# Attention with fp32r scores for two heads at a time, one in each half of TensorE's rows, and row maxima taken over two PSUM banks and one in turn

### Which function is being tuned?

```python
b, n, c = x.shape                                  # 2, 2048, 256
qkv = (x @ w_qkv + b_qkv).reshape(b, n, 3, H, DH).transpose(2, 0, 3, 1, 4)   # H = DH = 16
q, k, v = (qkv[0], qkv[1], qkv[2])                 # rotary embedding is applied to q and k
scale = 1.0 / jnp.sqrt(jnp.asarray(DH, dtype=x.dtype))
attn = jnp.einsum('bhqd,bhkd->bhqk', q, k) * scale
attn = jax.nn.softmax(attn, axis=-1)
out = jnp.einsum('bhqk,bhkd->bhqd', attn, v)
...
x = x + 0.5 * _L0_ffn_ref(_layernorm(x, axis=-1), ...)   # experts, each token to 2 of 8
x = x + _L0_attn_ref(_layernorm(x, axis=-1), ...)
x = x + 0.5 * _L0_ffn_ref(_layernorm(x, axis=-1), ...)
```

### What was edited?

Two heads form a pair, in rows 0 to 63 and 64 to 127 of the operands. Each q and k value is split into two fp32r parts in place of three bf16 ones, so a head has 48 rows (three products of parts) and, in the scores, two more for the maximum. A unit is now a pair of heads with half of the queries: 32 units of 16 steps, and a step has as many matmuls, maxima and exponentials of the same column counts as before. Successive pM matmuls alternate between the heads, as do the two pS of each exponential. VectorE takes the maxima of banks 0 and 1 with one instruction and those of bank 2 with another, in turn, in each run of 32 scores ten times, and the last two scores one by one. The rows of the maxima go from SBUF to SBUF without HBM between. The projection stage loses the middle part with its subtraction on VectorE and its copy on ScalarE; the subtraction for the low part stays on GpSimd, with an fp32r result.

```diff
+QROWS = 3 * DH
 MROWS = QROWS + PARTS
+SIDE = 64
+PAIRS = NH // 2
+UNITS = 2 * PAIRS
+HT2 = T // 2 // P
 LEAD = 5
-HEADS = 4
-LOADS = 12 * 16
-EARLY = 4
+BUFS = 2
+CYCLE = 2 * BUFS
+LOADS = 8 * 16
+MROW_LOADS = 2 * 16
+EARLY = 15
 FT = 4
 HT = P // DH
 HH = CAP // 2
...
+            view = qk_parts.rearrange("(b w g as h d) t -> w b g as h d t", b=B, w=2, g=FT // 2, h=HT, d=HALF)
+            b, g = n // (H // 2), (n // (HT // 2)) % 2
+            for e in range(2):
+                at_head = (bass.ds(b, 1), bass.ds(g, 1))
+                h = bass.ds((n % (HT // 2)) * 2 + e, 1)
+                r = SIDE * e
+                qs = view[(0,) + at_head + (slice(None), h)].rearrange("b g as h d t -> (b g as h) d t")
+                ks = view[(1,) + at_head + (slice(None), h)].rearrange("b g as h d t -> (b g as h) d t")
+                sp.dma_start(dq[r:r + 2 * DH, :].bitcast(F32), qs).then_inc(sm, 16)
+                sp.dma_start(dk[r:r + DH, :].bitcast(F32), ks[0:2]).then_inc(sm, 16)
+                sp.dma_start(dq[r + 2 * DH:r + QROWS, :].bitcast(F32), qs[0:2]).then_inc(sm, 16)
+                sp.dma_start(dk[r + DH:r + QROWS, :].bitcast(F32), ks).then_inc(sm, 16)
+
+
+        def max_scores(pe, bank, q, k, half, s):
+
+            e, j, t = s % 2, (s // 2) % 4, half * HT2 + s // 8
+            r = SIDE * e
+            return nc.tensor.matmul(bank, q[r:r + QROWS, t * P:(t + 1) * P], k[r:r + QROWS, j * CHUNK:(j + 1) * CHUNK],
+                                    start=True, stop=True)
...
-                spl = [sb(scope, f"spl{r}", [P, PARTS, CHUNK], BF16) for r in range(RING)]
+                spl = [sb(scope, f"spl{r}", [P, PARTS, CHUNK], F32R) for r in range(RING)]
...
                     def lowest(n, r):
-                        pool.wait_ge(mid, n + 1)
-                        nc.gpsimd.tensor_tensor(out=spl[r][:, 2, :], in0=rem[r][:], in1=spl[r][:, 1, :], op=ALU.subtract).then_inc(low, 1)
+                        pool.wait_ge(hi, n + 1)
+                        nc.gpsimd.tensor_tensor(out=spl[r][:, 1, :], in0=tr[r][:], in1=spl[r][:, 0, :], op=ALU.subtract).then_inc(low, 1)
...
-                    def remainder(n, r):
-                        dve.wait_ge(hi, n + 1)
-                        wait(dve, low, n - RING + 1)
-                        nc.vector.tensor_tensor(out=rem[r][:], in0=tr[r][:], in1=spl[r][:, 0, :], op=ALU.subtract).then_inc(rem_made, 1)
...
-                hk = [hk0] + [sb(scope, f"hk{r}", [MROWS, T], BF16) for r in range(1, HEADS)]
+                hq = [hq0] + [sb(scope, f"hq{r}", [P, T], F32R) for r in range(1, BUFS)]
...
+                bank = [b for banks in sets for b in banks]
+                ends = list(accumulate(len(banks) for banks in sets))
+                size = {e: len(banks) for e, banks in zip(ends, sets)}
 
                 before_bank = [max(r for r in range(s - MS, s) if bank[r % MS] == bank[s]) + 1 for s in range(MS)]
...
+                    def max_to_rows(x, r):
+
+                        f = r % 2
+                        sp.wait_ge(m_turned, x + 1)
+                        for e in range(2):
+                            row = SIDE * e + QROWS
+                            dst = hq[r // 2][row:row + PARTS, f * (T // 2):(f + 1) * (T // 2)].bitcast(F32)
+                            at = e * PARTS * HT2
+                            sp.dma_start(dst, mt[at:at + PARTS * HT2, :]).then_inc(m_rows[f], 16)
+
...
+                        sp.wait_ge(o_out, x + 1)
+                        for e in range(2):
+                            dst = attn[bass.ds((x // 2) * 64 + 32 * e, 32), f * (T // 2):(f + 1) * (T // 2)]
+                            sp.dma_start(dst.rearrange("r (j t) -> j r t", j=2), oe[f][64 * e:64 * (e + 1), :]).then_inc(o_stored[f], 16)
                     run(sp, body)
 
                     sp.wait_ge(den_stored, 16)
...
+                    def maxima(x, r, s0, s1):
+
+                        if s0 == 0 and r % 2 == 0:
+                            pe.wait_ge(hd_loaded[r // 2], LOADS * (x // CYCLE + 1))
+                        for s in range(s0, s1):
+
+                            wait(pe, m_reduced, MS * x + before_bank[s])
+                            max_scores(pe, pM[:, bank[s], :], hq[r // 2], hk[r // 2], r % 2, s).then_inc(m_scored, 1)
+
+                    def scores(x, u, g, r):
+
+                        wait(pe, exped, HALFS * x + 2 * u + g - 1)
+                        c = (2 * (r % 2) + g) * CHUNK
+                        for e in range(2):
+                            ins = nc.tensor.matmul(pS[:, g, e, :], hk[r // 2][SIDE * e:SIDE * e + MROWS, u * P:(u + 1) * P],
+                                                   hq[r // 2][SIDE * e:SIDE * e + MROWS, c:c + CHUNK], start=True, stop=True)
                         ins.then_inc(scored, 1)
 
-                    def values(n, u, q):
-
-                        pe.wait_ge(exped, HALFS * n + 2 * u + 2)
+                    def values(x, u, r):
+
+                        pe.wait_ge(exped, HALFS * x + 2 * u + 2)
                         if u == 0:
-                            pe.wait_ge(v_ready, n + 1)
-                            wait(pe, o_out, n)
-                        for j in range(4):
-                            ins = nc.tensor.matmul(pO[32 * j:32 * (j + 1), :], vh[q][:, u, :], pt[u % RING][:, j * CHUNK:(j + 1) * CHUNK],
-                                                   start=(u == 0), stop=(u == KT - 1))
+                            pe.wait_ge(v_ready, x // 2 + 1)
+                            wait(pe, o_out, x)
+                        for e in range(2):
+                            for g in range(2):
+                                j = 2 * e + g
+                                ins = nc.tensor.matmul(pO[32 * j:32 * (j + 1), :], vh[r // 2][:, u, e, :], pt[u % RING][:, g, e, :],
+                                                       start=(u == 0), stop=(u == KT - 1))
                         ins.then_inc(summed, 1)
 
-                    for t in range(EARLY, LEAD):
-                        maxima(0, t, 0, 0, 4)
...
-                    def body(n, r):
...
+                    def body(x, r):
+                        real = not (isinstance(x, int) and x < 0)
                         for u in range(KT):
-                            h, t = maxima_of(n, u)
-                            mr = (r + (1 if t >= LEAD else 2)) % HEADS
+                            h, t = maxima_of(x, u)
+                            mr = (r + (1 if t >= LEAD else 2)) % CYCLE
                             if real:
                                 if u == 0:
-                                    if isinstance(n, int) and n == 0:
+                                    if isinstance(x, int) and x == 0:
                                         pe.wait_ge(inited, 1)
-                                    loaded(n, r)
-                                    pe.wait_ge(m_rows[q], 48 * (n // 2 + 1))
-                                scores(n, u, 0, r)
+                                    pe.wait_ge(m_rows[r % 2], MROW_LOADS * (x // 2 + 1))
+                                scores(x, u, 0, r)
 
                             if exists(h):
-                                maxima(h, t, mr, 0, 2)
+                                maxima(h, mr, 4 * t, 4 * t + 2)
                             if real:
-                                scores(n, u, 1, r)
+                                scores(x, u, 1, r)
                             if exists(h):
-                                maxima(h, t, mr, 2, 3)
+                                maxima(h, mr, 4 * t + 2, 4 * t + 3)
                             if real and u:
-                                values(n, u - 1, q)
-                            elif real and not (isinstance(n, int) and n == 0):
-                                values(n - 1, KT - 1, 1 - q)
+                                values(x, u - 1, r)
+                            elif real and not (isinstance(x, int) and x == 0):
+                                values(x - 1, KT - 1, (r - 1) % CYCLE)
                             if exists(h):
-                                maxima(h, t, mr, 3, 4)
+                                maxima(h, mr, 4 * t + 3, 4 * t + 4)
                     run(pe, body)
-                    values(NH - 1, KT - 1, 1)
...
-                    def reduce(h, t, q, j0, j1):
-                        for j in range(j0, j1):
-                            s = 4 * t + j
-                            dve.wait_ge(m_scored, MS * h + s + 1)
-                            nc.vector.tensor_reduce(out=mx4[q][:, t, j:j + 1], in_=pM[:, bank[s], :], axis=AX.X,
-                                                    op=ALU.max).then_inc(m_reduced, 1)
-
-                    def finish(h, u, q):
+                    def reduce(x, q, s0, s1):
+                        for end in ends:
+                            if not s0 < end <= s1:
+                                continue
+                            n = size[end]
```

(156 more changed lines are left out.)

171 lines of the change are left out of this document (63 added, 108 removed).

### Where does the old version spend its time?

The page is one execution under the profiler, slowest core; times in us unless marked ns, Lnnn a source line. Parts: engine busy times, 40 slices in busy tenths (PEclk is TensorE's granted clock), DMA queues, the critical chain, the costliest instruction groups (busy, mean ns, idle before and its releaser), DMA issues. The chain is left out here.

```text
span 2551.1 us, 40380 instructions
## 1 busy us (share of the span) xinstructions
PE 2248.4 (88%) x12753; PEld 1108.3 (43%) x12753; DVE 1984.1 (78%) x3678; ACT 1277.1 (50%) x1365; POOL 555.0 (22%) x629
## 2 busy tenths in 40 slices
PE   4289996677999999999999999999999996639998
PEld 4289995331222322222322222232232224539997
DVE  5467665888988888888888888888888845746765
ACT  2132221221566666666666666666676682222222
POOL 5634432663000000000000000000000002634443
PEclk9999998885999999999999999999999997769998
DMA  7534344222000100001001001000010012414442
GB/s 259 180 100 112 87 113 125 68 81 86 25 23 19 35 18 27 26 19 33 21 19 35 18 21 33 18 28 25 18 33 22 6 44 96 172 60 113 112 94 39
DMA packets 118870, 157.17 MB, mean 62 GB/s; under 512 B 28964, under 2 KB 94820, under 8 KB 118628
## 3 DMA queue, kind: packets, MB, share of 16 engines
q1 hardware_dynamic: 98564, 120.83, 14.6%
q0 software_dynamic: 17664, 27.41, 5.6%
q10 hardware_dynamic: 2464, 6.60, 0.7%
HBM read 94.55 MB, written 64.44 MB: 62 GB/s over the span
## 5 line engine op out<-in xcount | busy, mean ns | idle before, releaser
L1381 DVE TENSOR_REDUCE mx<-pM 128x1 f32<-128x512 f32 x2032 | 1287.3, 686 | 167.5 <-PE pM L1298 163.8
L1367 ACT ACTIVATE pt<-pS 128x1024 f32<-128x1024 f32 x1024 | 996.3, 1021 | 482.2 <-PE pS L1305 480.9
L1298 PE MATMUL pM<-hk,hq 96*128 96x512 bf16 x2032 | 717.4, 390 | 7.2 <-DVE mx L1381 1.6
L1305 PE MATMUL pS<-hq,hk 99*128 99x512 bf16 x2048 | 612.3, 381 | 14.4 <-issue 13.2
L1316 PE MATMUL pOv<-pt,vh 128*32 128x512 f32 x4096 | 548.4, 608 | 0.7 <-ACT pt L1367 0.7
L1298 PEld LDWEIGHTS pM<-hk,hq 96*128 96x128 bf16 x2032 | 196.5, 97 | 644.3 <-DVE mx L1381 464.5
L1305 PEld LDWEIGHTS pS<-hq,hk 99*128 99x128 bf16 x2048 | 197.2, 98 | 212.8 <-ACT pt L1367 25.3
L850 ACT ACTIVATE hfe<-pHe,b1ce 128x640 f32<-128x640 f32 x128 | 101.7, 795 | 351.5 <-PE pHe L801 187.4
L1423 POOL TENSOR_SCALAR ma<-mx 128x16 f32<-128x16 f32 x32 | 8.1, 255 | 987.2 <-DVE mx L1389 987.2
L1316 PEld LDWEIGHTS pOv<-pt,vh 128*32 128x32 f32 x4096 | 80.8, 108 | 219.9 <-issue 203.2
L573 POOL DMA_INDIRECT slots<-rowsr,destr x128 | 126.4, 987 | 50.3 <-issue 37.1
(11 more groups left out here) (162 smaller groups left out, 2834.9 us busy)
## 6 DMA issues: line engine op xcount, KB each, us to landing
W<-L_ffn_w SPq DMA_DIRECT2D x32, 1024.0 KB, 7.8
qk_parts<-spl SPq DMA_DIRECT2D x32, 384.0 KB, 2.5
XEe<-slots SPq DMA_DIRECT2D x16, 645.0 KB, 4.3
attn<-oe SPq DMA_DIRECT2D x32, 256.0 KB
hq<-qk_parts SPq DMA_DIRECT2D x64, 96.0 KB
hk<-qk_parts SPq DMA_DIRECT2D x64, 96.0 KB
slots<-empty ACTq DMA_DIRECT2D x8, 645.0 KB, 11.2
XR<-L_attn_x SPq DMA_DIRECT2D x8, 512.0 KB, 5.5
```

Of the source, the lines that this page charges most:

```text
L1298: nc.tensor.matmul(pM[:, bank[s], :], hq[r][0:QROWS, t * P:(t + 1) * P], hk[r][0:QROWS, j * CHUNK:(j + 1) * CHUNK], start=True, stop=True) ...
L1305: ins = nc.tensor.matmul(pS[:, g, j, :], hk[r][:, u * P:(u + 1) * P], hq[r][:, (2 * g + j) * CHUNK:(2 * g + j + 1) * CHUNK], start=True, s ...
L1367: nc.scalar.activation(pt[u % RING][:, g * 1024:(g + 1) * 1024], pS[:, g], ACT.Exp, scale=DH ** -0.5).then_inc(exped, 1)
L1381: nc.vector.tensor_reduce(out=mx4[q][:, t, j:j + 1], in_=pM[:, bank[s], :], axis=AX.X, op=ALU.max).then_inc(m_reduced, 1)
```

### How long did it take before?

| What | Value |
|---|---|
| median of 3 runs | 2551.67 us |
| profiled execution, span | 2551.1 us |
| TensorE matmul (PE) busy | 2248.4 us, 88% |
| VectorE (DVE) busy | 1984.1 us, 78% |
| ScalarE (ACT) busy | 1277.1 us, 50% |
| GpSimd (POOL) busy | 555.0 us, 22% |
| pM matmuls (L1298) | 2032, 717.4 us busy |
| maxima of pM on VectorE (L1381) | 2032, 1287.3 us busy |
| pS matmuls (L1305) | 2048, 612.3 us busy |
| pOv matmuls (L1316, 4096 records) | 548.4 us busy |
| exponentials on ScalarE (L1367) | 1024, 996.3 us busy |
| 1400 to 1800 us: PE / DVE / ACT busy | 393.31 / 351.70 / 272.74 us |
| granted TensorE clock there | 1.00 of full |

### Did it help?

New time over old: 1.0791, so slower.

The changed kernel takes 2751.42 us (median, 2747.62 to 2761.11) beside 2551.27 us for the kernel before: ratio 1.0791, 95% interval 1.0771 to 1.081. It is 7.9% slower, 101 us above the upper end of the predicted range.

What follows compares the result with a forecast made beforehand. TensorE was taken to bound the attention before, VectorE after, and VectorE the projection. Steps stay as before at 2.84 us, over 512 steps plus 5 us; the projection gains 18: 2551.7 + 5 - 18 = 2539 us, range 2440 to 2650.

Steps and rivals of the forecast that it cites:

- TensorE was the limit, and the change frees it: Attention: TensorE bounds the 2.83 us step; overlapping row halves cut its work to 2.0 us, and VectorE becomes the limit.
- the kind of loss: Attention: turns of the banks give most of VectorE's gain back, as both refills wait for the double maximum's end.
- the size of the waits: Attention: VectorE idles about 0.42 us a step, making 2.84 us a step with 2.42 us of maxima.
- The wait with the value products between the refills: Attention, twice in eight steps: VectorE idles 1.1 us while value products of 1.0 us stand between the two refills.
- The other waits: Attention: with a pS pair between the two refills, VectorE idles some 0.1 to 0.2 us.
- A double maximum saves little: VectorE in the attention: a double maximum takes 1.17 us, a single one 0.635; 32 scores take 19.3 us.
- The projection: Projection stage, bound by VectorE: it loses 32 subtractions of 0.75 us, of which 18 us count as gain.
- The named risk: Attention: row halves do not overlap, or TensorE's waits lower the clock; 3.05 us a step, 2645 us; slower overall 0.40.

### Why was the prediction wrong?

**The main cause.** The kernel became 200 us slower because of the maxima over two banks. For each 128x512 block of scores whose row maxima VectorE takes, TensorE fills one of three PSUM banks with a matmul, pM. With three banks in all, the two of a double maximum can be refilled only after it has ended, and only one single maximum covers the refill. TensorE executes its queue in order and has other work between the two refills: the score matmuls pS for the exponentials, or the products with the values, pOv. A step is the work for one block of 128 keys, with four such score blocks; in eight steps, one turn of the pattern of banks, VectorE waited 6.04 us. With single maxima put back, and the row halves and fp32r parts kept, the kernel took 2492.3 us: the sets of banks cost 259 us, the rest of the change gains 60 (2551.8 less 2492.3), 16.5 of them ahead of the attention's first pS and 47 from there to the last pOv, less 2.6 lost behind it in the profiled runs. With the sets alone put on the kernel before it took 2836.1 us, so the loss needs neither row halves nor fp32r.

**Right in kind, too high in size: TensorE was the limit, and the change frees it.** The prediction estimated TensorE's work at 2.0 us a step in place of 2.83. Matmuls in opposite row halves do overlap in the trace after: a pM and a pS start at the same 1505.12 us. The Trainium skill, in "TensorE: Matmul & The Clock Gate", Part 3, section "The mechanism", says that tiles in different row groups overlap; the trace agrees. But from the rows after, TensorE's work comes to an estimated 2.5 us a step, not 2.0: three pM and four pS in 1.05 (they start from 1511.43 to 1512.24, 0.24 apart at the end), 0.42 for the lone pM ahead of the value products (0.31 before), and 1.0 for the products. With the maxima one by one the step is 2.70 us, 0.13 less than before, and VectorE's four maxima take 2.48 of it; so the room that TensorE left was about 0.3 us a step and not 0.8.

**Right: the kind of loss.** The prediction said that the turns of the banks would give most of VectorE's gain back, named the refill of both banks after the double maximum, and the value products between the two refills as the worst place. With the value products moved behind the second refill the waits of 1.48 us vanish and the kernel took 2604.6 us, 147 us less than the change. Further, with two single instructions that both wait for the second bank it took 2597.4 us, with two that free their banks only together 2630.3 us, with neither constraint 2492.3: the late start and the late release each cost over 100 us, and the double instruction has both.

**Wrong: the size of the waits, the term on which the sum hung.** The prediction counted 0.42 us of waits a step, hence 2.84 us a step and almost no change in the attention. The trace shows 6.04 us in eight steps, 0.755 a step. This is the step of the prediction that failed. Where the 2.6 us more in eight steps come from:

- The wait with the value products between the refills was put at 0.1 + 0.2 + 1.0 + 0.43 - 0.635 = 1.1 us and measured 1.48, twice in eight steps. From the first refill to the value products pass 0.42 us (1503.70 to 1504.12), not 0.2, and from the second refill to VectorE's start 0.60 (1505.12 to 1505.72), not 0.43. The 0.43 came from a bf16 matmul of 96 rows; the fp32r one of 48 rows is listed with 0.49 us for 0.39, and its weight load with 0.18 for 0.10. It was also the time to the start of a single maximum; a double one starts 0.06 us later (0.49 against 0.43 in bf16, 0.60 against 0.53 in fp32r). This is 0.8 us in eight steps.
- The other waits were put at 0.1 to 0.2 us each, about 1.2 in eight steps. They measured 3.08, those of the next point among them: six of 0.37 to 0.73 us. A pS pair between the refills costs 0.37, because pM goes out 0.42 us behind the first and VectorE starts 0.49 later.
- Among these six waits is a case that was not counted at all: the value products stand just ahead of the first refill and hold it up, and a wait of 0.60 or 0.61 us follows. In the trace they hold the queue from 1510.43 to 1511.42, and the refills go at 1511.43 and 1511.76, 0.37 and 0.70 us after the double maximum had ended (at about 1511.06):

```profile
1507.91 3.78 DVE L1379 TENSOR_REDUCE mx<-pM 128x2 f32<-128x1024 f32 x4 [0.37 <-PE pM L969]
...
1510.43 1.07 PE L1315 MATMUL pOv<-pt,vh 128*32 128x512 f32 x8
...
1511.43 0.50 PE L969 MATMUL pM<-hk,hq 48*128 48x512 f32 x1
...
1511.76 0.40 PE L969 MATMUL pM<-hk,hq 48*128 48x512 f32 x1
...
1512.30 1.82 DVE L1379 TENSOR_REDUCE mx<-pM 128x2 f32<-128x1024 f32 x2 [0.60 <-PE pM L969]
```

Eight steps were forecast at 19.3 us of maxima and 3.4 of waits. They took 19.8 and 6.04, with 0.2 for the final maximum. The difference of 0.42 us a step from the forecast 2.84 to 3.26, over 512 steps, is 215 us; the attention grew by 203 over the kernel before.

**A double maximum saves little.** It took 1.19 us for two of 0.635 (1.82 us for a double and a single run together), as forecast with 1.17. This is 0.08 us for each double one, 0.8 us for 32 scores, against 6.04 us of waits there.

**The projection: right in itself, but it did not all arrive.** It lost 32 subtractions of VectorE and was forecast to gain 18 us; its last block of matmuls starts 18.9 us earlier (17.1 to 22.4 in the kernels with other orders of the maxima and the same projection). That the subtractions are the cause was not tested alone. The attention's first pS comes only 10.5 us earlier. The wait behind the last block is as before (8.13 us for a load, 8.16 before); what took the rest is again the double maxima, with 0.39 us of waiting behind nearly every pair while the first maxima are taken: from the first of them to the first pS it took 63.6 us, 55.1 before, and 55.3 with single maxima put back, where the first pS comes 16.5 us earlier than before. With the sets of banks alone on the kernel before it comes at 658.38, 12.8 us later.

**The named risk did not decide it.** As the strongest way to slower the prediction gave row halves that do not overlap, or a lower clock, with 3.05 us a step and 2645 us. They overlap. The granted clock was 1.00 in most windows of 40 us of the attention, before and after. After, it fell to 0.73 in one (1480 to 1520 us), and in six others between 700 and 2240 us to between 0.87 and 0.97:

```profile
1476.91 0.49 PE L969 MATMUL pM<-hk,hq 48*128 48x512 f32 x1 [0.87 <-DVE mx L1379]
1477.34 1.82 PE L1315 MATMUL pOv<-pt,vh 128*32 128x512 f32 x8
...
1480.86 0.79 PE L1302 MATMUL pS<-hq,hk 50*128 50x512 f32 x2 [0.98 <-issue]
```

The value products take 1.82 us in place of 1.06 already at 1477.34, after waits of TensorE of 0.94, 1.15 and 0.87 us, of a length that the turns have elsewhere at the full clock too; the longer stops of 0.98 and 2.86 us come only after that. But the turn of the pattern that takes 3.26 us a step runs at the full clock, so the slower step is not the clock's. Nor is the loss: the mean granted clock of the whole run was 0.94 in the changed kernel, in the one with single maxima put back, which is 259 us faster, in the kernel before, and in that kernel with the sets of banks alone, which is 284 us slower. How much these dips cost by themselves was not isolated.

**Left open.** Whether the longer 0.42 and 0.60 us come from fp32r or from the row halves was not separated. With bf16 and full rows, and the sets alone, the same stretches are 0.32 and 0.49 us and the wait is 1.27; both are waits for a double maximum, so its own 0.06 us is in either.

### What carries over to other kernels?

One instruction over several buffers saves its fixed cost, but it starts when the last of them is full and frees the first when all are done. With three banks, a set of two leaves one bank as cover, and what must be compared is that cover (0.64 us here) with everything that the producer, executing in order, may have between and just ahead of the two refills (up to 2.1 us here), not the busy time saved. When a change has two parts, forecast each alone: here one gained 2.3% and the other lost 11%. Where a loop between two engines is close to its limit, go through a whole turn of the pattern with latencies of the new instructions, since six small waits of about half a microsecond came to as much as the two large ones.

### What did the runs show of the hardware that was not expected?

- A 128x512 matmul in a row half, with 48 rows in fp32r, starts together with one in the other half, but takes longer until its reader starts: behind the value products 0.53 us for a single maximum and 0.60 for a double one, where the bf16 one of 96 rows took 0.43 and 0.49. Away from the value products the fp32r one takes 0.49 for a double maximum as well (1507.42 to 1507.91). Whether fp32r, the row half or the change from the value products does it was not separated. Its weight load is listed with 0.18 us for 0.10, though it loads half as many rows.
- The costs of two constraints on the same buffers were nearly additive: 105 us for the late start, 138 for the late release, 259 for the double instruction, which has both.
